# Local attention with the mix turned around and its heads on row halves of TensorE

## The edit

The similarities no longer use a block-diagonal operand: each head is a matmul of its own with 64 rows of contraction, even heads on the upper half of the array's rows, odd heads on the lower half, and the two halves write to different banks of PSUM. The moving operand is 64 columns wide in place of 128, and there are twice as many matmuls. The mix swaps its operands: the values (64 rows by 64 columns) are stationary, the turned probabilities (64 rows by 32 columns) move, and the result is in PSUM already turned, so the eight transposes of the mixed rows and their copy's PSUM source go; again there are 64 matmuls in place of 32. The probabilities are divided by their sums before they are turned. A matmul of one bf16 column (`claim`) goes ahead of both groups. ScalarE copies the turned keys at once and not in two halves. `q_t`, `probs_t` and `o_t` are doubled, the output weights are loaded in another order of heads, and all engines have a new order of phases in a step.

```diff
-        self.k_t = st.sbuf("k_t", [P, 2, PAIRS, 2, WINDOW + P])
-        self.v_span = st.sbuf("v_span", [P, 2, WINDOWS, 2, PAIRS * HEAD_DIM])
+        self.k_t = st.sbuf("k_t", [P, 2, PAIRS, WINDOW + P])
+        self.v_span = st.sbuf("v_span", [P, 2, WINDOWS, PAIRS * HEAD_DIM])
...
+        for a in range(2):
+            for b in range(2):
+                sp.dma_start(self.wo[b * HEAD_DIM:(b + 1) * HEAD_DIM, 4 * a:4 * a + 4, :], rows[a, b]).then_inc(self.wo_loaded, 16)
 
     def load_norm(self, sp, l):
         ln_g, ln_b = self.dram[4:6]
...
             @block.tensor
             def _(pe):
                 lower, upper = range(PAIRS // 2), range(PAIRS // 2, PAIRS)
+                halves = slice(0, P // 2), slice(P // 2, P)
+
+                def head(t, c, e):
+
+                    return t[:, e * 512 + c * HEAD_DIM:e * 512 + (c + 1) * HEAD_DIM]
...
                     for c in pairs:
                         for w in range(WINDOWS):
                             rows = slice(w * WINDOW, (w + 1) * WINDOW)
-                            mm = pe.matmul(sim_ps[rows, c * 2 * SPAN:(c + 1) * 2 * SPAN], q_t[:, c, rows],
-                                           k_t[:, t.s, c, :, w * WINDOW:w * WINDOW + SPAN],
-                                           start=False, stop=(c == PAIRS - 1), skip_group_check=True)
+                            for e, half in enumerate(halves):
+                                mm = pe.matmul(head(sim_ps, c, e)[rows], q_t[half, t.s, c, rows],
+                                               k_t[half, t.s, c, w * WINDOW:w * WINDOW + SPAN],
+                                               start=False, stop=(c == PAIRS - 1), skip_group_check=True)
                     mm.then_inc(sim_psum, 1)
 
                 def turn_probs(t):
@@ -1141,25 +1153,27 @@
                         mm = pe.transpose(turn_ps[:, c * P:(c + 1) * P], probs[:, t.s, c * P:(c + 1) * P], consts.ident[:])
                     mm.then_inc(pt_psum, 1)
 
-                def mix(t, pairs):
-
-                    for c in pairs:
-                        for w in range(WINDOWS):
-                            rows = slice(w * WINDOW, (w + 1) * WINDOW)
-                            mm = pe.matmul(kv_ps[rows, c * P:(c + 1) * P], probs_t[:, c, rows],
-                                           v_span[:, t.s, w, :, c * HEAD_DIM:(c + 1) * HEAD_DIM], start=True, stop=True)
+                def claim(dst, column, start):
+
+                    pe.matmul(dst[:, 0:1], consts.ident_b[:], column, start=start, stop=start, skip_group_check=True)
+
+                def mix(t, groups):
+
+                    for w in range(WINDOWS):
+                        rows = slice(w * WINDOW, (w + 1) * WINDOW)
+                        for m in groups:
+                            for a in (0, 1):
+                                for b in (0, 1):
+                                    c, at = 2 * m + b, (4 * a + m) * P + w * WINDOW
+                                    mm = pe.matmul(kv_ps[halves[b], at:at + WINDOW], v_span[halves[a], t.s, w, c * HEAD_DIM:(c + 1) * HEAD_DIM],
+                                                   probs_t[halves[a], t.s, c, rows], start=True, stop=True)
                     mm.then_inc(mix_psum, 1)
-
-                def turn_mixed():
-                    for c in range(PAIRS):
-                        mm = pe.transpose(turn_ps[:, c * P:(c + 1) * P], mixed[:, c * P:(c + 1) * P], consts.ident[:])
-                    mm.then_inc(ot_psum, 1)
 
...
                         up((0, 1), up_psum)
+                    if p2:
+                        if m1:
+                            pe.wait_ge(ot_ready, m1.N + 1)
+                        elif p1:
+                            pe.wait_ge(k_normed, p1.N + 1)
+                        project(p2, 1, kv_ps, wk_loaded, k_psum)
...
-                        pe.wait_ge(mixed_done, m1.N + 1)
+                        if p2:
+                            pe.wait_ge(q_normed, p2.N + 1)
+                        elif t:
+                            pe.wait_ge(sim_sub, t.N + 1)
+                        onto_mask(p1)
...
-                            pe.wait_ge(pt_ready, m1.N + 1)
-                        turn_mixed()
...
-                            pe.wait_ge(sim_sub, t.N + 1)
-                        onto_mask(p1)
+                        pe.wait_ge(probs_normed, t.N + 1)
+                        turn_probs(t)
...
+                        pe.wait_ge(kt_ready, p1.N + 1)
+                        claim(sim_ps, zero_b[:], False)
+                        similarities(p1, lower)
...
                         similarities(p1, upper)
...
                     if t:
                         if p2:
...
                         pe.wait_ge(pt_ready, t.N + 1)
                         pe.wait_ge(v_moved[t.s], MOVES * (t.M + 1))
-                        mix(t, lower)
-                    if p2:
-                        if t:
-                            pe.wait_ge(pt_ready, t.N + 1)
-                        pe.wait_ge(q_roped, p2.N + 2)
-                        turn_qk(p2, Q, qt_psum)
-                    if t:
-                        mix(t, upper)
+                        claim(kv_ps, consts.ident_b[:, 0:1], True)
+                        mix(t, (0, 1))
+                        mix(t, (2, 3))
...
+                    if p2:
...
+                        pe.wait_ge(q_roped, p2.N + 2)
+                        turn_qk(p2, Q, qt_psum)
...
-                        for e in range(2):
-                            rows = slice(e * HEAD_DIM, (e + 1) * HEAD_DIM)
-                            mm = act.copy(k_t[rows, p1.s, :, e, WINDOW:], turn_ps[rows].rearrange("p (c k) -> p c k", c=PAIRS))
...
+                        act.copy(k_t[:, p1.s, :, WINDOW:], turn_ps.rearrange("p (c k) -> p c k", c=PAIRS)).then_inc(kt_ready, 1)
...
-                        act.wait_ge(ot_psum, m1.N + 1)
-                        act.copy(o_t[:], turn_ps.rearrange("p (c k) -> p c k", c=PAIRS)).then_inc(ot_ready, 1)
...
+                        act.wait_ge(mix_psum, 2 * t.N + 2)
+                        act.copy(o_t[:, t.s], kv_ps.rearrange("p (c k) -> p c k", c=PAIRS)).then_inc(ot_ready, 1)
...
+                        dve.wait_ge(total_inv, t.N + 1)
+                        dve.tensor_tensor(heads(probs[:, t.s, :]), heads(probs[:, t.s, :]), by_head(total[:, t.s, :]),
+                                          ALU.mult).then_inc(probs_normed, 1)
...
+                        dve.tensor_tensor(by_parity(probs[:, p1.s, :]), halved(sim_ps), by_head(top[:, p1.s, :]).rearrange("p (e c) k -> p e c k", e=2),
+                                          ALU.subtract).then_inc(sim_sub, 1)
...
-                        dve.wait_ge(mix_psum, 2 * t.N + 2)
-                        dve.tensor_tensor(heads(mixed[:]), heads(kv_ps), by_head(total[:, t.s, :]), ALU.mult).then_inc(mixed_done, 1)
```

More of the change, by code:

```diff
@@ L863, in load_output @@
     def load_output(self, sp, l):
-        sp.dma_start(self.wo[:], self.dram[3][l].rearrange("(c p) n -> p c n", p=P)).then_inc(self.wo_loaded, 16)
+        rows = self.dram[3][l].rearrange("(m b a d) n -> a b d m n", b=2, a=2, d=HEAD_DIM)
+        for a in range(2):
+            for b in range(2):
+                sp.dma_start(self.wo[b * HEAD_DIM:(b + 1) * HEAD_DIM, 4 * a:4 * a + 4, :], rows[a, b]).then_inc(self.wo_loaded, 16)
     def load_norm(self, sp, l):
@@ L939, in local_stage @@
         total = st.sbuf("total", [P, 2, HEADS])
-        probs_t = st.sbuf("probs_t", [P, PAIRS, P])
-        mixed = st.sbuf("mixed", [P, INNER])
-        o_t = st.sbuf("o_t", [P, PAIRS, P])
+        probs_t = st.sbuf("probs_t", [P, 2, PAIRS, P])
+        zero_b = st.sbuf("zero_b", [P, 1], BF16)
+        o_t = st.sbuf("o_t", [P, 2, PAIRS, P])
         stats = st.sbuf("stats", [P, 2, 2, 6])
@@ L974, in local_stage @@
         by_head = lambda t: t.rearrange("p (h o) -> p h o", o=1).to_broadcast([P, HEADS, HEAD_DIM])
+        halved = lambda t: t.rearrange("p (e c d) -> p e c d", e=2, d=HEAD_DIM)
+        by_parity = lambda t: t.rearrange("p (c e d) -> p e c d", e=2, d=HEAD_DIM)
         K, Q = 0, 1
@@ L1175, in step @@
                             pe.wait_ge(qt_ready, p1.N + 1)
[L1176 to L1179, removed]
+                        elif m1:
+                            pe.wait_ge(pt_ready, m1.N + 1)
                         up((0, 1), up_psum)
+                    if p2:
[4 more added lines that the diff above has]
+                        project(p2, 1, kv_ps, wk_loaded, k_psum)
+                    if m2:
+                        if pair(m4):
+                            pe.wait_ge(xn_done, 4 * m4.M + 4)
+                        elif p2:
+                            pe.wait_ge(xst_ready, p2.N + 1)
+                        elif pair(m5):
+                            pe.wait_ge(ffn_added, TILES + m5.M)
+                        pe.wait_ge(ot_ready, m2.N + 1)
+                        project_out(m2)
                     if p1:
@@ L1234, in step @@
```

(123 more changed lines are left out.)

71 lines of the change are left out of this document (17 added, 54 removed).

## What the kernel has to compute

```python
def attn_layer(x, Wqkv, qs, ksc, Wo):          # 16 heads of 64, windows of 32 rows
    q, k, v = (sh(t) for t in jnp.split(x @ Wqkv, 3, -1))
    q = l2norm(q) * qs
    k = l2norm(k) * ksc
    q = q * cos * scale + rotate_half(q) * sin * scale
    k = k * cos * inv + rotate_half(k) * sin * inv
    # local attention: each window of 32 rows sees itself and the window before
    sim = jnp.einsum('bhwie,bhwje->bhwij', bq, bk2) * QK_SCALE
    sim = jnp.where(mask, -jnp.finfo(sim.dtype).max, sim)
    attn = jax.nn.softmax(sim, -1)
    out = jnp.einsum('bhwij,bhwje->bhwie', attn, bv2)
    return out.transpose(0, 2, 1, 3).reshape(b, n, INNER) @ Wo

def ffn_layer(x, g, bln, W1, b1, W2, b2):
    a, gate = jnp.split((layernorm(x) * g + bln) @ W1 + b1, 2, -1)
    return a * jax.nn.gelu(gate, approximate=False) @ W2 + b2
```

## Baseline

| what | value |
|---|---|
| median of 3 runs | 2085.36 us (2080.61 to 2086.12) |
| the profiled execution, time / span | 2087.21 us / 2085.4 us |
| PE busy | 1863.5 us (89%), 20373 matmuls |
| PEld busy | 1362.1 us (65%) |
| DVE busy | 1667.8 us (80%) |
| ACT busy | 1373.8 us (66%) |
| POOL busy | 1209.2 us (58%) |
| mean granted TensorE clock | 0.961 |

### Its profile

How to read it: one execution, slowest core, us unless ns; L and a number is a source line. 1 busy time by engine, 2 the same in 40 slices (tenths; PEclk the granted TensorE clock), 3 DMA queues, 4 the chain that set the end, 5 groups by cost and what they waited for, 6 DMA issues and landing times. The chain is left out here.

```text
span 2085.4 us, 52503 instructions
## 1 busy us (share of the span) xinstructions
PE 1863.5 (89%) x20373; PEld 1362.1 (65%) x20373; DVE 1667.8 (80%) x2496; ACT 1373.8 (66%) x2231; POOL 1209.2 (58%) x996
## 2 busy tenths in 40 slices
PE   4176679999999999998999999999999999999994
PEld 2144446777776767776777776777766777677774
DVE  7986578888887888887888887888887888888874
ACT  3033457777776777776777776777776777777763
POOL 2214376666666666665566664666666666666641
PEclk7588999999999999999999999999999999999997
DMA  0002022222222222222223222223222222222220
GB/s 26 11 0 84 1 57 65 65 59 76 72 69 65 62 59 76 64 71 72 52 60 84 72 61 59 59 62 87 72 52 68 60 79 72 63 72 53 60 60 21
DMA packets 95123, 124.23 MB, mean 60 GB/s; under 512 B 27916, under 2 KB 42192, under 8 KB 94928
## 3 DMA queue, kind: packets, MB, share of 16 engines
q1 hardware_dynamic: 94928, 121.55, 23.0%
HBM read 20.03 MB, written 1.05 MB: 10 GB/s over the span
## 5 line engine op out<-in xcount | busy, mean ns | idle before, releaser
L1427 POOL TENSOR_TENSOR local_roped<-local_roped,local_turned 128x1024 f32<-128x1024 f32 x192 | 454.1, 2365 | 166.0 <-DVE local_roped L1484 150.9
L1420 POOL TENSOR_TENSOR local_turned<-local_normed,local_tables 128x512 f32<-128x512 f32 x384 | 500.4, 1324 | 0.1
L1418 POOL TENSOR_TENSOR local_hold_p<-all_zero 128x1 f32<-128x1 f32 x192 | 117.5, 612 | 470.0 <-DVE local_normed L1478 464.4
L1107 PE MATMUL psum<-front_wqkv,local_xs_t 128*128 128x512 f32 x768 | 370.3, 605 | 1.5 <-DVE local_probs L1526 0.8
L1472 DVE TENSOR_REDUCE local_sums<-local_squares 128x16 f32<-128x1024 f32 x192 | 233.3, 1215 | 167.3 <-ACT local_squares L1313 167.3
L1351 ACT COPY front_k_t<-psum 64x1024 f32<-64x1024 f32 x192 | 193.1, 1006 | 102.7 <-PE psum L1120 101.6
L1484 DVE TENSOR_TENSOR local_roped<-local_normed,local_tables 128x1024 f32<-128x1024 f32 x192 | 238.5, 1242 | 12.4 <-DVE local_normed L1478 4.2
L1116 PE MATMUL psum<-front_wqkv,local_xs_t 128*128 128x512 f32 x384 | 201.0, 605 | 52.3 <-DVE local_hid_t L1489 42.8
L1478 DVE TENSOR_TENSOR local_normed<-psum,local_rnorm 128x1024 f32<-128x1024 f32 x192 | 231.0, 1203 | 9.5 <-ACT local_rnorm L1320 9.5
L1388 ACT COPY local_q_t<-psum 128x1024 f32<-128x1024 f32 x96 | 97.2, 1013 | 208.9 <-PE psum L1120 208.9
L1313 ACT ACTIVATE local_squares<-psum 128x1024 f32<-128x1024 f32 x192 | 196.4, 1023 | 56.7 <-PE psum L1107 54.4
(11 more groups left out here) (207 smaller groups left out, 3224.4 us busy)
## 6 DMA issues: line engine op xcount, KB each, us to landing
front_v_span<-local_v_rows SPq DMA_DIRECT2D x576, 128.0 KB, 2.4
front_v_span<-local_v_rows SPq DMA_DIRECT2D x380, 64.0 KB, 2.0
front_wqkv<-in_L_ffn_Wqkv SPq DMA_DIRECT2D x18, 512.0 KB, 3.6
front_wo<-in_L_ffn_Wo SPq DMA_DIRECT2D x6, 512.0 KB, 4.8
front_w<-in_L_ffn_W SPq DMA_DIRECT2D x6, 341.0 KB
rwkv_xin<-in_L_attn_x SPq DMA_DIRECT2D x2, 512.0 KB, 4.1
all_rotary<-in_rotary SPq DMA_DIRECT2D x1, 1024.0 KB, 6.3
out<-final_y SPq DMA_DIRECT2D x2, 512.0 KB, 3.2
```

The lines of the kernel that those rows point to most:

```text
L1107: mm = pe.matmul(dst[:, c:c + 512], xs_t[:, t.s, 0:P], wqkv[:, part * INNER + c:part * INNER + c + 512], start=True, stop=True)
L1420: pool.tensor_tensor(heads(turned[:])[:, :, half:half + HALF], heads(normed[:, which, t.s, :])[:, :, HALF - half:HEAD_DIM - half], tab[:, ...
L1427: pool.tensor_tensor(roped[:, which, t.s, :], roped[:, which, t.s, :], turned[:], ALU.add).then_inc(roped_done, 1)
```

## Forecast, written ahead of the run

TensorE was taken to bound the local stage. Per tile, 0.87 us for transposes plus 0.3 for shorter streams less 0.2 for claims and waits made 1.0 us, 95 us in all: 2085 - 95 = 1990 us, range 1890 to 2190.

## Measured

The kernel now needs 3.5% more time.

The changed kernel takes 2155.59 us (median of 4 runs, 2145.71 to 2170.3) against 2084.3 us before: a ratio of 1.035, with a 95% interval of 1.0287 to 1.0413. It is slower, although TensorE is busy for less time.

What follows compares the result with a forecast made beforehand.

Steps and rivals of the forecast that it cites:

- The forecast of 1.0 us a tile: Local stage: net gain per tile, 0.87 + 0.3 - 0.2 us, or 95 us in all.
- TensorE sets the pace: Local stage, 600 to 1100 us: TensorE is the limit, busy 479.79 of 500 us, VectorE 408.58, ScalarE 361.73.
- VectorE's trade of one pass for another: Local stage: VectorE swaps one pass over 1024 columns for another and is not the limit; its 82% busy leaves room.
- The eight transposes of mixed rows: TensorE, each tile: these transposes go for certain, saving 0.87 us a tile, 84 us over 96 tiles.
- Row halves work side by side: Similarities and mix: if a pair costs no more than one did, groups stay about 2 us; shorter streams save perhaps 0.3.
- Claims and new waits: TensorE, each tile: two new one-column matmuls and some waits from the new order cost about 0.2 us.
- The clock was taken as constant: TensorE, local stage: seen at nearly the full clock before; the sum has no term for a change of clock.
- The strongest way to the slower side: Mix and similarities: 31 ns is issue price, 128 more instructions cost 4.0 us a tile, about 2380 us; slower overall 0.33.

## Review

### Why the prediction was wrong

**The main cause.** The kernel is slower because TensorE runs dry of instructions. The change doubles the instructions of two groups that follow closely, similarities and mix, to 256 loads and 256 matmuls a tile in about 3.8 us (1.77 for the similarities and 2.0 for a fed mix). The blocks that hold them do not arrive at that rate. Writing out TensorE's inner loop gave the instructions of 24 more tiles to fetch, with 657 loads and matmuls each, and took 61 more blocks, so a block holds some 260 instructions or 130 pairs. As an estimate, these last 1.6 to 2.0 us at the new 12.3 to 15.6 ns a pair and lasted 4.0 us at the old 31 ns. From the start of a fetch to TensorE's restart the trace shows 2.6 us. The test is in three numbers. With the similarities alone in the new form the kernel took 2066.0 us, 17 less than the kernel before, measured beside it (2083.4). With all else of the change but the old similarities it took 2073.8 us, 8 less than the kernel before, measured beside it (2082.0). If the two parts only added up, the whole would take about 2084 - 17 - 8 = 2059 us; it takes 2155.6. The missing 97 us belong to neither part, but to both together.

**What it adds up to.** Where TensorE sees no fetch, at the full clock, four tiles took 69.38 us after the change and 73.74 before, 1.09 us a tile less. The forecast of 1.0 us a tile holds there. Over the whole local stage, 57.6 us longer in the trace, the gain was outweighed: idle time that ends behind a fetch rose from 1.4 to 102 us, and TensorE's busy time at 1.2 GHz rose from 20 to 174 us. Since the projections' passes take 853 ns at that level and 429 at 2.4 GHz, about half of this time is lost, an estimated 77 us more than before. With that taken off, TensorE's work shrank by 17 + 77 = 94 us, and its other idle time by 26 us. The sum is -94 + 77 + 101 - 26 = 58 us.

**Why it is the fetch and not the array.** Writing out TensorE's inner loop, with the same matmuls in the same order, moved the changed kernel from 2155.6 to 2223.0 us and left the kernel before where it was (ratio 0.9998). With the change, tiles inside the loop took 18.2 us and straight ones 19.5 us; before, they took 18.6 and 18.3. With windows 2 and 3 of the mix left out, tiles that see no fetch took the same 17.35 us as with the whole mix, yet the kernel was 158 us faster. Inside a mix the matmuls stopped where no semaphore stands, 78.7 us over the span. The restarts followed the end of a 16 KB fetch of instructions by about 1.4 us. The Trainium skill, "Runtime: NRT & Kernel Launch", section Instruction fetch mechanics, says that instructions come in 16 KB blocks of 256 and that their fetch is mostly hidden, since they are issued more slowly than they arrive. The blocks agree with the trace, where 198 fetches brought 3.24 MB; that they stay hidden does not hold here. The Trainium skill also says there that kernels prefer full unrolling where possible; here the written-out loop cost 67 us.

**Step by step.**

- *TensorE sets the pace.* Right. It was busy for 479.79 of 500 us before, and its stalls showed in the time. It did not stay so: in tiles without a fetch after the change, VectorE is busy for 64.92 of 69.38 us (61.22 of 73.74 before), and with half of the mix left out TensorE was busy for 0.75 us a tile less there and nothing was gained (69.40 us for four tiles, and 69.38). VectorE's trade of one pass for another was not free either; its busy time rose by 0.9 us a tile.
- *The eight transposes of mixed rows save 0.87 us a tile, 84 us.* Borne out where no fetch falls: there all terms together took 1.01 us a tile off TensorE's busy time (71.62 to 67.58 us for four tiles), and the tile got 1.09 us shorter. With the old similarities put back into the change only 8 us of gain were left in all. That kernel copies the keys in two halves again, and TensorE waits for that copy, 26.1 us in 1000 or 0.5 us a tile.
- *Row halves work side by side, so the groups do not get dearer and shorter streams give some 0.3 us.* Right in size: 12.3 ns a pair in the similarities, which fell from 2.16 to 1.77 us a tile. The mix, when fed, gave nothing: about 2.0 us before and after. How far the halves overlap is open. In the similarities four column groups alone would need an estimated 13.6 ns a pair, little more than was seen; the mix's 15.6 ns would not need the row halves to overlap at all.
- *Claims and new waits cost about 0.2 us a tile.* This is the step that failed. The waits named there were those of the new order. The stall for instructions was not in the sum: 0.85 us a tile in the mix alone, and 102 us in all.
- *The clock was taken as constant.* This was the second miss, and it follows from the first: the clock fell from 0.961 to 0.925, an estimated 77 us in slower matmuls. It is a companion of the stalls: 0.98 in the layer's loop tiles and 0.94 in the straight ones, and 0.964 once the old similarities were back. After one idle stretch of 2.8 us, where TensorE's program jumps back for the next layer, the projection of k took 2.61 us and not 1.88, with the clock granted at 1.2 GHz and not 2.4 for a part of it. Idle time is so paid for a second time, in slower matmuls.
- *The strongest way to the slower side was a price of 31 ns for issuing each pair, with 2380 us.* That mechanism is refuted by the 12.3 ns. The loss came from the opposite: the pairs are issued so fast that the supply of instructions ends. The range was drawn up to 2190 us for this rival's sake, so that it held the measured 2155.6 us was luck. The forecast direction and the 1990 us were wrong.

**What stays open.** The 101 us of waiting for instructions and the 77 us of lower clock are a reckoning from one trace; no run separated them, since the two come together. What sets the 17.35 us a tile when instructions are at hand was not tested; VectorE, busy for 94% of it, is the nearest candidate. The 2059 us for the sum of the parts is rough too: in the loop's four tiles, which then see one fetch at most, the parts alone gain little (73.26 us with the similarities alone, 72.62 with the rest alone, 73.74 before) and both together 4.36 us. Moving the transposes of q into the middle of the mix cut the stalls in it from 44.1 to 13.1 us in 1000, but lengthened the step by 1.7 us in the loop, so it does not show what the kernel would gain from better-spread instructions.

### What to carry to other kernels

When matmuls are split into smaller ones that share the array, count instructions as well as columns: add up the loads and matmuls of neighbouring groups, and compare the time that a block of them lasts with the time from the start of a fetch to the restart that the trace shows, here 2.6 us. A pause labelled "issue" in the middle of a group, where no semaphore stands, is the sign, and a loop beside straight code with the same work is a free experiment. Read the stretches without a fetch first: they show what the change is worth when it is fed. Two changes that each gain may lose together, so time each alone before keeping both; here the similarities alone were worth 0.9%.

### What the runs showed that I had not expected

- TensorE starts a load and a matmul of 64 x 32 every 12.3 ns. A group of 64 such pairs took 0.79 us.
- The quarter-array mix, fed without a pause, takes 2.0 us for 128 pairs, 15.6 ns each: the same as 64 pairs that use the full rows.
- In tiles that see no fetch the change gains 1.09 us a tile, and leaving out half of the mix gains nothing more there (69.38 and 69.40 us for four tiles).
- From the start of a 16 KB fetch to the restart of TensorE passed about 2.6 us, of which the records show 1.1 us as the transfer and 1.4 us behind its end.
- The same code was faster in a loop than written out: 18.2 against 19.8 us for the same 36 tiles.
